# Keys and values of the first 512 tokens from un-normalised sums, with the layer norm applied behind the product

### Which function is being tuned?

```python
# layer 0, its end
out = group_norm_nchw(einsum('nchw,oc->nohw', y, w_out) + b_out, gn2_scale, gn2_offset)
t = _to_tokens(x + out)                    # 1024 tokens x 512 channels
# layer 1
h = _ln_t(t) * rsqrt(mean(_ln_t(t)**2) + 1e-6) * g
q, k, v = h @ wq.T, h @ wk.T, h @ wv.T     # 512, 256 and 256 columns
Q, K = _phi(q / 8), _phi(k)                # phi(x) = max(elu(x), -0.99) + 1
KV, K_sum = sum_s(K * v), sum_s(K)
Z = Q @ K_sum
t = t + (Q * KV / (Z + 1e-6)) @ wo.T
t = t + ffn(_ln_t(t))                      # clipped and rounded to 1/7
```

### What does the change do?

For the first 512 tokens k and v are now products of the residual sum itself. Each 128-channel chunk of the sum is split into hi and lo (`x1h`, `x1l`) as it becomes ready, and 12 matmuls for it run between the transposes (`RAW_HI`, `RAW_LO`). Column sums of the weights are taken once near the end of attention (`WSUM`, 32 matmuls of one column). When mean and scale of the tokens are known, they are spread over the partitions by matmuls against an identity (`BCAST`), and VectorE subtracts mean times column sum (`RAW_U`); GpSimd multiplies by the scale. The projections left are q of the first half, k and v of the second, q of the second, in this order. The `warm` matmuls are taken out; the transposes of tokens 512 to 1023 move into the first projection left.

```diff
-OUT_N = [(0, 0), (1, 0), (2, 0), (3, 0), (3, 1), (0, 1), (1, 1), (2, 1)]
-X1_POOL = [(1, 0), (0, 1), (1, 1)]
-X1_DVE = [(0, 0), (2, 0), (3, 0), (3, 1), (2, 1)]
+OUT_N = [(1, 0), (2, 0), (3, 0), (3, 1), (0, 1), (1, 1), (2, 1)]
+X1_POOL = [(0, 1), (1, 1)]
+X1_DVE = [(0, 0), (1, 0), (2, 0), (3, 0), (3, 1), (2, 1)]
+RAW = 4
+E_ORDER = [0, 1, 8, 9, 10, 11, 4, 5, 12, 13, 14, 15]
+T1_BANK = [5, 6, 7, 0, 7, 0, 5, 6]
+HT_BANK = [7, 0, 5, 6]
+WSUM_AT = 56
...
+            def WSUM():
...
+                for i in range(RAW):
+                    os = slice((4 + i) * P, (5 + i) * P)
+                    for c in range(CT):
+                        for w in (w1h, w1l):
+                            ins = pe.matmul(PS[:, 4, i:i + 1], w[:, c, os], ones16[:, 0:1],
+                                            start=c == 0 and w is w1h, stop=c == CT - 1 and w is w1l)
...
-            group_mean(0, mv2, 3, 4, g2_mean_in, 2, g2_mean)
-            group_var(0, gn, 3, 4, g2_var_in, 2, g2_var)
+            def RAW_HI(c):
+                if c == 0:
+                    pe.wait_ge(op_ev, 5)
+                pe.wait_ge(xhi_ok, c + 1)
+                for i in range(RAW):
+                    os = slice((4 + i) * P, (5 + i) * P)
+                    pe.matmul(PS[:, BK[i], :], w1h[:, c, os], x1h[c], start=c == 0, stop=False)
+                    pe.matmul(PS[:, BK[i], :], w1l[:, c, os], x1h[c], start=False, stop=False)
+
+            def RAW_LO(c):
+                pe.wait_ge(xlo_ok, c + 1)
+                for i in range(RAW):
+                    os = slice((4 + i) * P, (5 + i) * P)
+                    ins = pe.matmul(PS[:, BK[i], :], w1h[:, c, os], x1l[c], start=False, stop=c == CT - 1)
+                    if c == CT - 1:
+                        ins.then_inc(raw_mm, 1)
...
-            for c in range(CT):
-                for tt in range(4):
-                    T1(tt, c, last=3)
-            pe.wait_ge(g2_ab, 2)
-            warm(3, BK[7], wsg)
-            for c in (0, 1, 3):
-                for tt in range(4, 8):
-                    T1(tt, c, last=2)
-            pe.wait_ge(t1_ev, 1)
-            warm(4, BK[0], wsg)
+            RAW_HI(0)
+            group_mean(0, mv2, 3, 4, g2_mean_in, 2, g2_mean)
+            RAW_LO(0)
+            group_var(0, gn, 3, 4, g2_var_in, 2, g2_var)
+            RAW_HI(1)
+            for tt in range(3):
+                T1(tt, 0)
+                T1(tt, 1)
+            RAW_LO(1)
+            RAW_HI(2)
+            for tt in range(3):
+                T1(tt, 2)
+            RAW_LO(2)
+            for c in range(CT - 1):
+                T1(3, c)
+            for tt in range(4):
+                T1(tt, CT - 1)
+            RAW_HI(3)
+            RAW_LO(3)
+
+            def BCAST(i):
+                pe.wait_ge(i16_ok, 1)
+                pe.wait_ge(ms_ok, i + 1)
+                pe.wait_ge(t1_ev, i + 1)
+                for q in range(4):
+                    dst = PS[:, T1_BANK[i], q * P:(q + 1) * P]
+                    pe.matmul(dst, ms[:, i, 0, q:q + 1].to_broadcast([P, P]), ident16[:], start=True, stop=False)
+                    ins = pe.matmul(dst, ms[:, i, 1, q:q + 1].to_broadcast([P, P]), ident16[:], start=False, stop=True)
+                ins.then_inc(bc_mm, 1)
...
-                if n == 0:
+                if n == 8:
                     for c in range(CT):
                         pe.wait_ge(hT_hi, c + 1)
                         pe.matmul(dst, w1h[:, c, os], hTh[:, c, half(hf)], start=c == 0, stop=False)
                         pe.matmul(dst, w1l[:, c, os], hTh[:, c, half(hf)], start=False, stop=False)
+                    for tt in range(4, 8):
+                        for c in range(CT):
+                            T1(tt, c)
...
-            to_cT(0, h_d, h_a, hT_mm)
-            for tt in range(4, 8):
-                T1(tt, 2, last=2)
-            PROJ(0)
-            for n in range(1, 3):
+            to_hT(0)
+            for n in range(8, 11):
                 PROJ(n)
-            to_cT(1, h_d, h_a, hT_mm)
-            for n in range(3, 13):
+            to_hT(1)
+            PROJ(11)
+            for n in range(4, 8):
                 PROJ(n)
+            PROJ(12)
             Z(0)
...
+            split4(0, mv3[:, 0:4, 0])
+            residual(2, 1)
+            dve.wait_ge(t_pow, 2)
+            split4(1, aa[:, 0:4])
+            RAW_U(0)
             center(0, mv3, aa, na, t_pow, na_ok, h_d)
+            for i in range(1, RAW):
+                RAW_U(i)
             for i in range(4):
-                cT_lo(i, hTl, hTh, hT_hi, hT_lo)
+                cT_lo(i, HT_BANK[i], hTl, hTh, hT_hi, hT_lo)
+            CLAMP(0)
+            CLAMP(1)
...
+            PHI(0)
+            PHI(1)
+            center(1, mv3, aa, na, t_pow, na_ok, h_d)
+            QPHI(8)
+            for i in range(4, 8):
+                cT_lo(i, HT_BANK[i - 4], hTl, hTh, hT_hi, hT_lo)
+            KV(0)
+            KV(1)
+            for n in (9, 10, 11, 4, 5):
+                QPHI(n)
...
+            def RAW_U(i):
+                dve.wait_ge(raw_mm, i + 1)
+                dve.wait_ge(bc_ok, 1)
+                vec.scalar_tensor_tensor(out=U[:, i, :], in0=bc[:, 0, :], scalar=nws[:, i:i + 1], in1=PS[:, BK[i], :],
+                                         op0=ALU.mult, op1=ALU.add).then_inc(raw_u, 1)
...
+            pool.wait_ge(bc_ok, 2)
+            for i in range(2):
+                pool.wait_ge(raw_u, i + 1)
+                nc.gpsimd.tensor_tensor(U[:, i, :], U[:, i, :], bc[:, 1, :], ALU.mult).then_inc(raw_q, 1)
...
+            for i in range(2):
+                pool.wait_ge(kf_ok, i + 1)
+                nc.gpsimd.tensor_tensor(U[:, i, :], Kf[:, i, half(0)], bc[:, 1, :], ALU.mult).then_inc(raw_ks, 1)
```

More of the change, by code:

```diff
@@ L60 @@
 BK = [1, 2, 3, 4, 5, 6, 7, 0]
-OUT_N = [(0, 0), (1, 0), (2, 0), (3, 0), (3, 1), (0, 1), (1, 1), (2, 1)]
-X1_POOL = [(1, 0), (0, 1), (1, 1)]
-X1_DVE = [(0, 0), (2, 0), (3, 0), (3, 1), (2, 1)]
+OUT_N = [(1, 0), (2, 0), (3, 0), (3, 1), (0, 1), (1, 1), (2, 1)]
+X1_POOL = [(0, 1), (1, 1)]
+X1_DVE = [(0, 0), (1, 0), (2, 0), (3, 0), (3, 1), (2, 1)]
 X_ORDER = [0, 1, 3, 2]
 Q1 = [(4, 0), (5, 0), (6, 0), (7, 0), (4, 1), (5, 1), (6, 1), (7, 1)] + [(q, hf) for hf in range(HF) for q in range(CT)]
+RAW = 4
+P_ORDER = [8, 9, 10, 11, 4, 5, 6, 7, 12, 13, 14, 15]
+E_ORDER = [0, 1, 8, 9, 10, 11, 4, 5, 12, 13, 14, 15]
+T1_BANK = [5, 6, 7, 0, 7, 0, 5, 6]
+HT_BANK = [7, 0, 5, 6]
+WSUM_AT = 56
 class Count:
@@ L106, in build @@
         g7 = sb("g7", [P, 1])
+        ident16 = sb("ident16", [P, P], F16)
+        ones16 = sb("ones16", [P, 2], F16)
+        nws = sb("nws", [P, RAW])
+        ms = sb("ms", [P, 2, 2, 4], F16)
         ones_mean = sb("ones_mean", [P, P])
@@ L163, in build @@
         zTh, zTl = region(2), region(3)
+        x1h, x1l = [xl[:, c, 0:TH] for c in range(CT)], [xl[:, c, TH:T] for c in range(CT)]
+        bc = xh[:, 1:3, :].rearrange("p c t -> p (c t)").bitcast(F32).rearrange("p (s t) -> p s t", t=TH)
+        dump = xh[:, 3, :].bitcast(F32)
         K1r = f16v(R3, 0, 3 * T).rearrange("p (s t) -> p s t", t=T)
@@ L171, in build @@
         fo = R3[:, T:5 * T].rearrange("p (s c) -> p s c", c=C)
+        U = R3[:, 3 * T:5 * T].rearrange("p (s t) -> p s t", t=TH)
         P32 = [RP[:, 0:T], RP[:, T:2 * T], xl[:, 0:2, :].rearrange("p c t -> p (c t)").bitcast(F32)]
@@ L225, in build @@
         zT_mm, zT_hi, zT_lo, ff_mm, f1_ok, f7_ok, f2_ok, f_ok, f_ok_p = sem("zT_mm"), sem("zT_hi"), sem("zT_lo"), sem("ff_mm"), sem("f1_ok"), sem("f7_ok"), sem("f2_ok"), sem("f_ok"), sem("f_ok_p")
+        i16_ok, wsum_mm, wsum_ok, xhi_ok, xlo_ok = sem("i16_ok"), sem("wsum_mm"), sem("wsum_ok"), sem("xhi_ok"), sem("xlo_ok")
+        raw_mm, ms_ok, bc_mm, bc_ok = sem("raw_mm"), sem("ms_ok"), sem("bc_mm"), sem("bc_ok")
+        raw_u, raw_q, raw_ks = sem("raw_u"), sem("raw_q"), sem("raw_ks")
         o_dma = sem("o_dma")
@@ L467, in AV @@
                         pe.wait_ge(y_ok, g // 4 - 1)
+                    if g == WSUM_AT:
+                        pe.wait_ge(wsum_ok, 1)
                     if g % 8 == 4 and g // 8 < H - 1:
@@ L494, in YT @@
                 ins.then_inc(yt_mm, 1)
+            def WSUM():
+                pe.wait_ge(w1_hi, 8)
+                pe.wait_ge(w1_lo, 8)
+                pe.wait_ge(memsets, 4)
+                pe.wait_ge(y_ok, WSUM_AT // 4 - 1)
+                for i in range(RAW):
[4 more added lines that the diff above has]
+                                            start=c == 0 and w is w1h, stop=c == CT - 1 and w is w1l)
+                ins.then_inc(wsum_mm, 1)
             for g in range(UNITS + 1):
@@ L509, in _ @@
                     YT(YT_AT[g])
+                if g == WSUM_AT:
+                    WSUM()
             AV(UNITS - 2, 0)
@@ L548, in _, with T1 @@
             OP(3, 1, range(1, CT))
-            group_mean(0, mv2, 3, 4, g2_mean_in, 2, g2_mean)
-            group_var(0, gn, 3, 4, g2_var_in, 2, g2_var)
-            def T1(tt, c, last):
```

(227 more changed lines are left out.)

### What does the profiler show before the change?

How to read it: one execution, slowest core, us unless ns; L and a number is a source line. 1 busy time by engine, 2 the same in 40 slices (tenths; PEclk the granted TensorE clock), 3 DMA queues, 4 the chain that set the end, 5 groups by cost and what they waited for, 6 DMA issues and landing times.

```text
span 361.1 us, 6978 instructions; the slowest of 8 cores (359.0 to 361.1 us)
## 1 busy us (share of the span) xinstructions
PE 323.0 (89%) x2941; PEld 180.1 (50%) x2941; DVE 237.9 (66%) x376; ACT 220.5 (61%) x272; POOL 204.5 (57%) x110
## 2 busy tenths in 40 slices
PE   0199999999899999999999997996899999999990
PEld 0134444444366666666666664543645445455540
DVE  2697677674676666767666562055876447899886
ACT  1181474576999999999999995045655222421471
POOL 2179856900799999999999999002610000221253
PEclk9999999999999999999999999998799999999997
DMA  7991494200011303030310000000000000000014
GB/s 188 295 334 79 107 319 98 60 1 0 2 46 45 83 9 89 2 89 4 89 31 3 31 2 4 0 0 0 2 0 2 1 0 3 0 2 0 2 75 158
DMA packets 8303, 20.34 MB, mean 56 GB/s; under 512 B 1616, under 2 KB 2000, under 8 KB 7632
## 3 DMA queue, kind: packets, MB, share of 16 engines
q1 hardware_dynamic: 8272, 19.90, 19.3%
HBM read 11.49 MB, written 2.10 MB: 38 GB/s over the span
## 4 chain that ended last, share of the span: by engine, by line
PE 64%; issue 11%; DVE 11%; POOL 6%; ACT 5%; DMA 3%; SPq 0%; ACTq 0%; POOLq 0%; DVEq 0%
PE PS L303 10%; PE PS L305 10%; PE PS L304 10%; PE PS L398 5%; POOL RP L926 4%; PE PS L455 4%; PE PS L454 3%; PE PS L350 3%; DMA xn<-in_xT 3%; PE PS L474 2%; PE PS L476 2%; PE PS L478 2%; PE PS L361 2%; PE PS L584 2%; POOL x_lo L926 2%
## 5 line engine op out<-in xcount | busy, mean ns | idle before, releaser
L1045 DVE TENSOR_REDUCE mx<-PS 128x1 f32<-128x1024 f32 x64 | 78.4, 1224 | 37.3 <-PE PS L398 37.3
L926 POOL TENSOR_TENSOR RP<-RP 128x1024 f16<-128x1024 f32 x32 | 67.9, 2137 | 20.6 <-ACT RP L795 20.6
L795 ACT ACTIVATE RP<-PS 128x1024 f16<-128x1024 f32 x48 | 49.0, 1021 | 0.0
L454 PE MATMUL PS<-R 128*128 128x512 f16 x128 | 48.5, 379 | 0.3 <-DVE R L1031 0.3
L455 PE MATMUL PS<-R 65*128 65x512 f16 x128 | 48.6, 380 | 0.0
L791 ACT ACTIVATE RP<-PS 128x1024 f32<-128x1024 f32 x43 | 44.1, 1025 | 5.4 <-PE PS L455 2.1
L474 PE MATMUL PS<-V,RP 128*128 128x65 f16 x384 | 40.2, 193 | 2.3 <-POOL RP L926 2.2
L474 PEld LDWEIGHTS PS<-V,RP 128*128 128x128 f16 x384 | 35.5, 96 | 10.2 <-POOL RP L926 5.8
L476 PE MATMUL PS<-V,RP 128*128 128x64 f16 x384 | 40.2, 195 | 0.0
L478 PE MATMUL PS<-V,RP 128*128 128x65 f16 x384 | 40.1, 192 | 0.0
L398 PE MATMUL PS<-R 128*128 128x512 f16 x128 | 38.1, 379 | 1.2 <-DVE mx L1045 1.1
(11 more groups left out here) (200 smaller groups left out, 780.6 us busy)
## 6 DMA issues: line engine op xcount, KB each, us to landing
R<-R SPq DMA_DIRECT2D x48, 128.0 KB, 2.5
R<-in_w SPq DMA_DIRECT2D x1, 2048.0 KB, 14.0
out<-R SPq DMA_DIRECT2D x8, 256.0 KB, 2.1
xn<-in_xT SPq DMA_DIRECT2D x3, 512.0 KB, 7.4
RP<-in_w_pairs SPq DMA_DIRECT2D x3, 512.0 KB, 12.8
RP<-in_w_v SPq DMA_DIRECT2D x1, 1024.0 KB, 11.9
R<-in_w_ffn SPq DMA_DIRECT2D x1, 1024.0 KB, 16.3
R<-in_w_out SPq DMA_DIRECT2D x1, 1024.0 KB, 18.4
```

The lines of the kernel that those rows point to most:

```text
L454: pe.matmul(dst, K1r[:, s1, kt], Q1r[:, s1, half(hf)], start=True, stop=False)
L926: nc.gpsimd.tensor_tensor(Pl[g % 4], P32[g % 3], Ph[g % 4], ALU.subtract).then_inc(plo, 1)
L1045: vec.tensor_reduce(mx[:, h % 2, tt:tt + 1], PS[:, 6:8, :], AX.XY, ALU.max).then_inc(mx_red, 1)
```

### What were the times without the change?

| | us |
|---|---|
| median of 3 runs | 363.93 (363.54 to 364.2) |
| profiled execution | 363.05 |
| its span on the slowest core (1) | 361.1 |
| PE, DVE, ACT, POOL busy in the span | 323.0, 237.9, 220.5, 204.5 |
| chain that ended last | PE 64%, issue 11%, DVE 11%, POOL 6%, ACT 5% |

### Faster or slower?

Slower: a run takes 2.0% more time than it did.

The changed kernel takes 371.0 us (370.84 to 371.86, median of 4 runs) against 363.74 us (363.14 to 364.2): ratio 1.0205, 95% interval 1.0183 to 1.0228, so 7.3 us slower by the medians. Its profiled execution took 370.84 us, with a span of 368.7 us on the slowest core (core 5).

The account below looks back on a forecast made before the run. Bound: TensorE's wait from 247.4 to 264.06 us, then nearly full projections, with VectorE's phi and Z chain releasing SEL(0). 10.4 - 5.6 - 1.5 - 1.0 = 2.3 us gained, against 0.7 and 2 us: net +0.4, 364.4 us, range 361.0 to 367.4.

Parts of the forecast that it names:

- the cost of what was put into attention: Late in attention: WSUM's 32 weight loads were to cost 0.7 us, counted against the gain.
- Taking 48 matmuls (10.4 us) from behind the wait, and what the longer wait gives back: Between layer 0's last output product and first projection: 10.4 us of matmuls move into the gap, which grows; 2.3 us gained.
- The last token tile of the first half: Before mean and scale: 36 raw matmuls (7.8 us) and the transposes precede it, so its evacuation ends near 262.4 us.
- The first projection left: After the gap: it starts near 269.7 us, 5.6 us later, as the chain up to the transposes back grows.
- another term: Gap while statistics and scale are made: TensorE nearly idle some 5 us, transposes and first projection partly half clock, 2 us.
- the second half's 16 transposes: Behind the gap: moving these transposes there adds 1.5 us net.
- what VectorE costs: After the gap: four more subtractions, and one phi costs about 2.07 us; being co-critical was put at 1.0 us.
- VectorE as the engine that sets the pace: Chain to SEL(0): VectorE, with four more subtractions and about 2.07 us per phi, becomes co-critical, put at 1.0 us.
- The strongest way to the other side: Across the gap: raw products keep the clock at full speed and the gained 2.3 us pass to SEL(0), giving 361.8 us.

### Why was the prediction wrong?

**Main cause.** The kernel became 7.3 us slower (371.0 against 363.74 us) because of one small instruction that the prediction left out: a copy of the 128 by 128 identity from float32 to float16 on VectorE, put in the middle of attention, where GpSimd subtracts without a pause. It took 11.7 us instead of 0.22 us, ended only when GpSimd ran out of input, and let TensorE stand for 7.2 us, as TensorE was waiting for VectorE. With this copy alone added to the kernel before, the kernel took 370.51 us (6.8 us more); with the whole change but the copy moved behind attention, 364.67 us; with the copy made by ScalarE at the same point, where it took 0.31 us, 364.88 us.

The Trainium skill, page "SBUF — State Buffer", section "Who interferes with whom", says that copies and casts on VectorE can take the pair of ports that it shares with GpSimd, and that of such an instruction and a GpSimd one the second to issue fully waits for the first. The traces agree that it waits, and go further: the copy waited not for one GpSimd instruction of 2.1 us but for all six that followed one another without a gap, 11.7 us. The kernel before had a small instance in its own trace, on all eight cores: an operation of VectorE with two inputs in SBUF on one element per partition took 1.23 us, ending as a GpSimd instruction of 1.26 us ended, where its like took 0.16 us.

```profile
250.00 1.23 DVE L972 TENSOR_TENSOR gn<-gn 128x1 f32<-128x1 f32 x1
...
249.95 1.26 POOL L931 TENSOR_TENSOR R<-R,xn 128x512 f32<-128x512 f32 x1 [3.23 <-ACT R L705]
```

**The forecast was +0.4 us (364.4 us, within 361.0 to 367.4); the step that failed is the cost of what was put into attention.** The prediction gave that stretch one term, 0.7 us for the 32 one-column matmuls on TensorE, and nothing for VectorE's part. The matmuls were not under-sized: with the copy out of the way, attention ended 0.43 us later between the slowest cores and no later between the medians of the eight. The copy alone cost 6.8 us, and it had no term in the sum.

**Taking 48 matmuls (10.4 us) from behind the wait, and what the longer wait gives back.** This was near. With the copy moved behind attention the change is slower by 0.34% (0.22% to 0.46%), or 0.9 us by the medians, where +0.4 us had been forecast. Its parts:

- The last token tile of the first half was said to be evacuated 14.8 us after the last evacuation of layer 0 began (at 262.4 against 247.57 us). It was 14.6 us (260.57 + 2.07 against 248.00 us). Raw products and transposes do queue up before it.
- The first projection left was said to start 5.6 us later than before. It started 7.5 us later, counted from the same mark (271.98 - 248.00 = 23.98 us, against 264.06 - 247.57 = 16.49 us), but 1.7 us of that is the transposes back at half clock (3.64 against 1.97 us), which the prediction had in another term. With TensorE kept at full clock by added matmuls it started 5.9 us later (273.34 - 250.95 = 22.39 us).
- The clock was granted at 0.69 and 0.63 in the two stretches of 5 us in and behind a wait in which TensorE had only 16 small matmuls to do. Keeping it busy there with 20 unused matmuls held the clock at 1.00 and took 2.4 us from the stretch from the last evacuation of layer 0 to `SEL(0)` (57.58 to 55.15 us); 2 us had been put down.
- At full clock the parts nearly add up as forecast. The stretch was 1.4 us shorter than before (55.15 against 56.54 us): 10.4 us of matmuls moved, less the 5.9 us, less 1.75 us for the second half's 16 transposes (280.76 to 282.51 us in the changed kernel; 1.5 forecast), would be 2.75 us. The 1.35 us between are an estimate, by difference, of what VectorE costs (1.0 forecast).
- VectorE as the engine that sets the pace was right in kind: in the changed kernel's chain of waits the end of the seam runs through VectorE and ScalarE, one phi after the other each 1.98 us (2.07 us had been read). The chain that ended last there (start, us, what), two rounds of phi and the end:

```profile
297.54 0.61 DVE R L1333
298.17 0.64 ACT R L934
298.83 0.69 DVE R L1342
299.52 0.61 DVE R L1333
300.15 0.64 ACT R L934
300.81 0.69 DVE R L1342
...
310.21 0.96 DVE RP L1397
311.20 0.24 DVE RP L1398
311.46 0.30 DVE RP L1399
311.81 0.23 PE PS L723
```

- Part of that length was the same collision as above: GpSimd's keys-times-scale products ran beside VectorE's centring, and moving them behind it brought 364.67 to 363.50 us, level with the kernel before (ratio 0.9994). That the two engines get in each other's way entered no term. This and the 20 matmuls were not tried together, so whether the change can win by both is not shown.

**The strongest way to the other side** (raw products hold the clock up, 361.8 us) did not come about: with the copy out of the way they held it at 1.00 up to 265 us, and then the wait for mean and scale, with nothing to fill it, let it fall. The time given for it also left out the forecast's own 0.7 us for the column sums: 363.93 - 2.3 + 0.7 is 362.3 us.

### What carries over to other kernels?

Before a VectorE instruction goes into a stretch, look at GpSimd's busy share there. A copy with a cast within SBUF, put behind a GpSimd stream without gaps, cost the rest of the stream here and not its own length, small as it was; operations with two inputs in SBUF cost the rest of the one GpSimd instruction that was running. Such one-off set-up work belongs where GpSimd is idle, or on ScalarE; the two places measured here were equal within their intervals. And price every added instruction of a change by engine and stretch, the ones of 0.2 us too.

### What did the runs show of the hardware beyond this?

- A VectorE copy that meets back-to-back GpSimd instructions (2.1 us each, six of them) is not let in between two of them: 11.70 us, and 11.76 us in the kernel before with the copy added. VectorE instructions that read PSUM ran beside the same stream in 0.75 us, as long as with GpSimd idle.
- It can close a ring: the copy waits for GpSimd, TensorE for VectorE, ScalarE for TensorE; only GpSimd's input running out frees it. Behind the stand of 7.2 us TensorE's clock was granted at 0.50 from 219 to 227 us, though TensorE worked again from 221.75 us.
- An operation with two inputs in SBUF was let in sooner. A scaling of two elements took 1.20 instead of 0.16 us and ended as the first of two back-to-back GpSimd instructions ended, on all eight cores. The centring of 128x512 elements behind it took 1.57 instead of 0.54 us and ended 0.3 us after the second; whether it would have waited for a third is not shown, as there was none. Beside GpSimd's power on two elements (0.88 us each) both kept their length.
